# Separate work orders for the engines, halved rope tables and another load order in a two-layer transformer kernel

**Trace summary.** The page is one execution under the profiler, slowest core; times in us unless marked ns, Lnnn a source line. Parts: engine busy times, 40 slices in busy tenths (PEclk is TensorE's granted clock), DMA queues, the critical chain, the costliest instruction groups (busy, mean ns, idle before and its releaser), DMA issues.

```text
span 164.1 us, 5467 instructions; the slowest of 8 cores (158.5 to 164.1 us)
## 1 busy us (share of the span) xinstructions
PE 134.7 (82%) x2255; PEld 89.5 (55%) x2255; DVE 120.6 (73%) x341; ACT 85.5 (52%) x193; POOL 82.9 (51%) x131
## 2 busy tenths in 40 slices
PE   7369978758998997799698498769999997998950
PEld 2045435445676785578586385524876764763100
DVE  1025889996767577999999987988995844685643
ACT  3011575676354443475575388848995543723300
POOL 1279399995496947355745638740400111535320
PEclk9956999985899999999999999999999999999555
DMA  6899800000000000000000000000000000000001
GB/s 109 230 233 396 306 26 0 6 2 4 6 4 4 0 4 0 4 0 0 0 4 2 0 4 0 0 4 0 6 4 6 4 4 0 4 0 20 15 1 32
DMA packets 2748, 5.92 MB, mean 36 GB/s; under 512 B 410, under 2 KB 1690, under 8 KB 2460
## 3 DMA queue, kind: packets, MB, share of 16 engines
...
...
## 4 chain that ended last, share of the span: by engine, by line
PE 44%; DVE 32%; issue 8%; ACT 8%; DMA 4%; POOL 2%; DVEq 0%; SPq 0%
PE banks L744 5%; PE banks L583 5%; DVE nrm L926 4%; DMA xin<-x_dram 4%; DVE maxima L981 4%; PE banks L544 4%; PE banks L607 4%; DVE acc L1114 3%; DVE moe_hidden L1103 3%; PE banks L610 3%; DVE k_blocks L972 2%; PE banks L753 2%; PE banks L742 2%; ACT k_q_rows L767 2%; PE banks L459 2%
## 5 line engine op out<-in xcount | busy, mean ns | idle before, releaser
L981 DVE TENSOR_REDUCE maxima<-banks 128x3 f32<-128x480 f32 (+2 forms) x44 | 25.3, 609 | 5.7 <-PE banks L556 4.8
L836 ACT ACTIVATE probs<-banks 128x512 f32<-128x512 f32 (+1 forms) x36 | 20.3, 584 | 16.4 <-PE banks L588 16.1
L1248 POOL TENSOR_TENSOR moe_hidden_pair<-moe_hidden,moe_hidden_pair 128x512 f16<-128x512 f32 x16 | 18.3, 1157 | 11.2 <-ACT moe_hidden_pair L767 11.2
L1201 POOL TENSOR_SCALAR ve<-mv 128x2 f32<-128x2 f32 (+1 forms) x16 | 3.1, 194 | 38.4 <-DVE mv L1020 27.1
L544 PE MATMUL banks<-k_blocks,k_q_rows 96*32 96x480 f16 (+3 forms) x224 | 16.8, 330 | 2.9 <-DVE maxima L981 2.1
L607 PE MATMUL banks<-probs,v_blocks 128*32 128x128 f32 (+3 forms) x448 | 15.6, 239 | 0.0
L610 PE MATMUL banks<-probs,in_small 128*32 128x128 f32 (+3 forms) x304 | 15.1, 269 | 0.0
L583 PE MATMUL banks<-k_q_rows,k_blocks 104*128 104x128 f16 (+3 forms) x224 | 14.4, 203 | 0.6 <-ACT k_q_rows L767 0.5
L767 ACT ACTIVATE k_q_rows<-banks 96x512 f16<-96x512 f32 (+1 forms) x20 | 11.3, 587 | 6.8 <-PE banks L565 4.0
L583 PEld LDWEIGHTS banks<-k_q_rows,k_blocks 104*128 104x128 f16 x224 | 11.0, 100 | 6.6 <-issue 4.2
L686 PE MATMUL banks<-ft_pair,m_pair 128*128 128x256 f16 x96 | 12.5, 273 | 2.2 <-DVE moe_hidden L1103 2.2
...
## 6 DMA issues: line engine op xcount, KB each, us to landing
...
in_rope<-w_rope ACTq DMA_DIRECT2D x1, 512.0 KB, 6.2
in_we<-w_we SPq DMA_DIRECT2D x1, 512.0 KB, 15.6
...
in_front<-w_front SPq DMA_DIRECT2D x1, 322.0 KB, 8.2
...
xin<-x_dram SPq DMA_DIRECT2D x2, 128.0 KB, 4.9
```

Of the source, the lines that this page charges most:

```text
L836: act.activation(probs[:, n_fill % 3, 0:n], bank(2 + n_fill % 2)[:, 0:n], ACT.Exp, scale=SCALE).then_inc(s_exp, 1)
L981: dve.tensor_reduce(mx[:, J, heads[0]:heads[0] + n], bank(n_fill % 2)[:, 0:wide * n].rearrange("p (a b) -> p a b", a=n), AX.X, ALU.max).th ...
L1248: pool.tensor_tensor(hp[:, u % 2, 1], hs[:, u % 2], hp[:, u % 2, 0], ALU.subtract).then_inc(s_hlo, 1)
```

**Old kernel.**

| what | before |
|---|---|
| median of 3 runs | 165.05 us (164.55 to 166.97) |
| the profiled execution's own time | 166.0 us |
| its span on the slowest core (core 2) | 164.1 us |
| spans of the 8 cores | 158.5 to 164.1 us |
| mean granted clock of the cores | 0.921 to 0.986 |

**Reference program.**

```python
x = x + L0_attn(layernorm(x))    # out = h + ffn(layernorm(h)), h = y + attention(layernorm(y) * g + b), with rope
x = x + L0_moe(layernorm(x))     # silu experts 128 -> 256 -> 128, top 2 of 8
x = x + L1_attn(layernorm(x))    # window 128, plus softmax over keys at stride 128, @ w_out.T + b_out
x = x + L1_moe(layernorm(x))     # linear experts 128 -> 128 with bias, top 2 of 8
...
q = apply_rope(q, cos, sin); k = apply_rope(k, cos, sin)
mask = (j <= i) & (i - j <= WINDOW_PER_SIDE)
probs = softmax(where(mask, q @ k * scale, -inf))
```

**Modification.** The one list is replaced by four, one for each engine, and the order in each is new throughout. VectorE normalizes the first half of the tokens ahead of the statistics of the second. ScalarE's `begin`, an Exp that stood first, stands behind `features(0,1)`; GpSimd's `clear_v` stands ahead of `rstd(0,0)`. The filler matmuls go from 29 to 20. The rope table is loaded as two tables, one for each half of the tokens; the second half of x moves from SyncE's queue to ScalarE's, between rope0 and identh, and `front` comes second in SyncE's queue. `ffn_up(0,0)` gets a wait of its own for the last maximum of tile 3, since its banks are no longer protected by the common order.

```diff
-ORDER = """
-    begin warm(0) half_stats(0,0) half_aggr(0,0) half_stats(0,1) half_aggr(0,1) rstd(0,0) rstd(0,1) norm(0,0)
-    turn_half(0,0) warm(1) features(0,0) base(0) project(0,0) rope_k(0) rope_q(0) rope(0,0) rope(0,1) high_k(0)
-    low_k(0) high_q(0) base(1) low_q(0) warm(2) spread(0,0,0) spread(0,0,1) norm(0,1) spread(0,0,2) warm(3)
...
+PE_ORDER = """
+    warm(0) turn_half(0,0) warm(1) project(0,0) warm(2) spread(0,0,0) spread(0,0,1) spread(0,0,2) warm(3)
+    spread(0,0,3) turn_half(0,1) v(0,0) max(0,0,0) max(0,0,1) max(0,0,2) max(0,0,3) project(0,1) max_rows(0,0)
+    max(0,1,0) max(0,1,1) exp(0,0,0) exp(0,0,1) max(0,1,2) exp(0,0,2) spread(0,1,0) spread(0,1,1) spread(0,1,2)
...
+ACT_ORDER = """
+    features(0,0) high_k(0) high_q(0) rows_act(0,0,0) rows_act(0,0,2) rows_act(0,0,3) blocks_act(0,0,2) v_place(0,0)
+    features(0,1) begin high_k(1) max_rows(0,0) high_q(1) exp(0,0,0) exp(0,0,1) exp(0,0,2) rows_act(0,1,0)
+    rows_act(0,1,2) blocks_act(0,1,1) rows_act(0,1,3) blocks_act(0,1,2) max_rows(0,1) v_place(0,1) exp(0,1,0)
...
+DVE_ORDER = """
+    begin half_stats(0,0) half_aggr(0,0) norm(0,0) half_stats(0,1) half_aggr(0,1) rope_k(0) rope(0,0) rope_q(0)
+    rope(0,1) low_k(0) low_q(0) norm(0,1) rows_dve(0,0,1) blocks_dve(0,0,0) blocks_dve(0,0,1) max(0,0,0) max(0,0,1)
...
+POOL_ORDER = """
+    begin clear_v rstd(0,0) base(0) rstd(0,1) blocks_pool(0,0,3) base(1) split_we(0) split_m2(0) blocks_pool(0,1,3)
+    split_m2(1) split_m2(2) rstd_tile(1,0) split_m2(3) rstd_tile(1,1) split_m1(0) split_m1(1) split_m1(2) rstd(2,0)
+    rstd_tile(1,2) split_m1(3) rstd_tile(1,3) hidden_low(0,0) hidden_low(0,1) split_we(1) hidden_low(0,2)
...
-SCHEDULE = list(steps_of(ORDER))
+ORDERS = {"PE": list(steps_of(PE_ORDER)), "ACT": list(steps_of(ACT_ORDER)), "DVE": list(steps_of(DVE_ORDER)),
+          "POOL": list(steps_of(POOL_ORDER))}
 PICKS = 6
-FILLS = [s[1:] for s in SCHEDULE if s[0] == "exp"]
+FILLS = [s[1:] for s in ORDERS["ACT"] if s[0] == "exp"]
 
 
 def numbered():
 
-    seen, number = {}, {}
-    for name, *args in SCHEDULE:
-        seen[name] = seen.get(name, 0) + 1
-        number[(name, *args)] = seen[name]
+    number = {}
+    for steps in ORDERS.values():
+        seen = {}
+        for step in steps:
+            seen[step[0]] = seen.get(step[0], 0) + 1
+            assert number.setdefault(step, seen[step[0]]) == seen[step[0]], step
     return number
 
 
@@ -195,7 +214,7 @@
 
 def picks_done(k, i, n):
 
...
-def run(steps):
-
-    for name, *args in SCHEDULE:
-        if name in steps:
-            steps[name](*args)
+def run(engine, steps):
+
+    for name, *args in ORDERS[engine]:
+        steps[name](*args)
...
-        cos_sin = IN["rope"][:].rearrange("p (a t) -> p a t", a=2)
+        cos_sin = [IN[f"rope{H}"][:].rearrange("p (a t) -> p a t", a=2) for H in range(2)]
...
-        WARM = (10, 2, 12, 2, 3)
+        WARM = (10, 2, 8, 0, 0)
...
-            for H in range(2):
-                sp.dma_start(xin[:, til(H)], x_v[:, til(H)]).then_inc(s_xin[H], 16)
+            sp.dma_start(xin[:, til(0)], x_v[:, til(0)]).then_inc(s_xin[0], 16)
             load("front")
...
                 pe.wait_ge(s_ft_t, done("features_tile", 0, 2 * H + 1))
+                if H == 0 and m == 0:
+                    pe.wait_ge(s_mdone, done("max", 0, 3, len(MAX_FILLS[3]) - 1))
                 if H == 1 and m == 2:
...
-            run({"warm": warm, "turn_half": turn_half, "project": project, "spread": spread, "v": v, "max": max_,
+            run("PE", {"warm": warm, "turn_half": turn_half, "project": project, "spread": spread, "v": v, "max": max_,
...
-            for n in ("ident", "rope", "identh"):
-                act.dma_start(IN[n][:], src[n]).then_inc(s_in[n], 16)
+            act.dma_start(IN["ident"][:], src["ident"]).then_inc(s_in["ident"], 16)
+            act.dma_start(IN["rope0"][:], src["rope0"]).then_inc(s_in["rope0"], 16)
+            act.dma_start(xin[:, til(1)], x_v[:, til(1)]).then_inc(s_xin[1], 16)
+            act.dma_start(IN["identh"][:], src["identh"]).then_inc(s_in["identh"], 16)
+            act.dma_start(IN["rope1"][:], src["rope1"]).then_inc(s_in["rope1"], 16)
...
-                dve.wait_ge(s_in["rope"], 16)
+                dve.wait_ge(s_in[f"rope{H}"], 16)
                 dve.wait_ge(s_kproj, done("project", 0, H))
-                d.mark(dve.tensor_tensor(rope_t[:, 0:2, tok(H)], pair(5), cos_sin[:, :, tok(H)], ALU.mult), "rope_k", H)
+                d.mark(dve.tensor_tensor(rope_t[:, 0:2, tok(H)], pair(5), cos_sin[H], ALU.mult), "rope_k", H)
 
             def rope_q(H):
                 dve.wait_ge(s_qproj, done("project", 0, H))
-                d.mark(dve.tensor_tensor(rope_t[:, 2:4, tok(H)], pair(6), cos_sin[:, :, tok(H)], ALU.mult), "rope_q", H)
+                d.mark(dve.tensor_tensor(rope_t[:, 2:4, tok(H)], pair(6), cos_sin[H], ALU.mult), "rope_q", H)
...
-        "rope": side(np.cos(ang[d // 2].astype(np.float64)).astype(f32),
-                     (np.sin(ang[d // 2].astype(np.float64)) * sign).astype(f32)),
+        **{f"rope{H}": side(cos[:, TH * H:TH * (H + 1)], sin[:, TH * H:TH * (H + 1)]) for H in range(2)},
```

More of the change, by code:

```diff
@@ L78 @@
          for tiles, _, _ in EXP[J]] for J in range(NJ)]
-ORDER = """
-    begin warm(0) half_stats(0,0) half_aggr(0,0) half_stats(0,1) half_aggr(0,1) rstd(0,0) rstd(0,1) norm(0,0)
-    turn_half(0,0) warm(1) features(0,0) base(0) project(0,0) rope_k(0) rope_q(0) rope(0,0) rope(0,1) high_k(0)
-    low_k(0) high_q(0) base(1) low_q(0) warm(2) spread(0,0,0) spread(0,0,1) norm(0,1) spread(0,0,2) warm(3)
[L89 to L148, removed]
-    tile_stats(4,1) tile_aggr(4,1) gate_exp(1,0) pv(1,2,2) pv(1,2,3) exp(1,3,0) pv(1,2,4) rstd_tile(4,1)
-    norm_tile(4,1) recip(1,2) turn_tile(4,1) features_tile(1,1) expert(0,1) weighed(0,5) divide(1,2)
-    weighed(0,4) exp(1,3,1) weighed(0,7) logits(1) peak(1,1) shift(1,1) pick(1,1,0) last_low(1) gate_exp(1,1)
-    weighed(0,6) joined(0,4) pick(1,1,1) pick(1,1,2) exp(1,3,2) pick(1,1,3) pick(1,1,4) out(1,2) pick(1,1,5)
-    joined(0,5) pv(1,3,0) exp(1,3,3) joined(0,6) residual(1,2) joined(0,7) tile_stats(4,2) tile_aggr(4,2)
-    rstd_tile(4,2) pv(1,3,1) gated(0,0) gated(0,1) exp(1,3,4) gated(0,2) pv(1,3,2) pv(1,3,3) norm_tile(4,2)
-    pv(1,3,4) recip(1,3) turn_tile(4,2) features_tile(1,2) divide(1,3) gated(0,3) last_low(2) logits(2)
-    peak(1,2) shift(1,2) pick(1,2,0) out(1,3) residual(1,3) expert(1,0) expert(1,1) tile_stats(4,3)
-    tile_aggr(4,3) rstd_tile(4,3) pick(1,2,1) pick(1,2,2) pick(1,2,3) pick(1,2,4) weighed(1,4) weighed(1,6)
-    norm_tile(4,3) joined(1,4) pick(1,2,5) turn_tile(4,3) features_tile(1,3) logits(3) gate_exp(1,2) last_low(3)
-    weighed(1,5) weighed(1,7) peak(1,3) shift(1,3) pick(1,3,0) expert(2,0) pick(1,3,1) pick(1,3,2) expert(2,1)
-    joined(1,5) pick(1,3,3) gate_exp(1,3) pick(1,3,4) pick(1,3,5) weighed(2,4) joined(1,6) joined(1,7)
-    gated(1,0) weighed(2,5) expert(3,0) weighed(2,6) gated(1,1) weighed(2,7) gated(1,2) joined(2,4) joined(2,5)
-    joined(2,6) gated(1,3) gated(3,0) expert(3,1) gated(3,4) gated(3,1) gated(3,5) joined(2,7) gated(2,0)
-    gated(3,2) gated(2,1) gated(3,3) gated(3,6) gated(2,2) gated(3,7) gated(3,8) gated(2,3)
@@ new lines @@
+PE_ORDER = """
+    warm(0) turn_half(0,0) warm(1) project(0,0) warm(2) spread(0,0,0) spread(0,0,1) spread(0,0,2) warm(3)
+    spread(0,0,3) turn_half(0,1) v(0,0) max(0,0,0) max(0,0,1) max(0,0,2) max(0,0,3) project(0,1) max_rows(0,0)
+    max(0,1,0) max(0,1,1) exp(0,0,0) exp(0,0,1) max(0,1,2) exp(0,0,2) spread(0,1,0) spread(0,1,1) spread(0,1,2)
+    max(0,1,3) pv(0,0,0) max(0,1,4) spread(0,1,3) max(0,1,5) pv(0,0,1) pv(0,0,2) v(0,1) max(0,2,0) max(0,2,1)
+    max_rows(0,1) out(0,0) max(0,2,2) exp(0,1,0) max(0,2,3) max(0,2,4) exp(0,1,1) max(0,2,5) exp(0,1,2) pv(0,1,0)
+    max(0,3,0) max(0,3,1) pv(0,1,1) exp(0,1,3) exp(0,1,4) pv(0,1,2) pv(0,1,3) max_rows(0,2) pv(0,1,4) turn_tile(1,0)
+    max(0,3,2) max(0,3,3) exp(0,2,0) exp(0,2,1) out(0,1) exp(0,2,2) max(0,3,4) pv(0,2,0) pv(0,2,1) max(0,3,5)
+    exp(0,2,3) exp(0,2,4) turn_tile(1,1) pv(0,2,2) ffn_up(0,0) ffn_up(0,1) ffn_up(0,2) max_rows(0,3) pv(0,2,3)
+    pv(0,2,4) exp(0,3,0) ffn_down(0) exp(0,3,1) out(0,2) exp(0,3,2) pv(0,3,0) exp(0,3,3) exp(0,3,4) pv(0,3,1)
+    pv(0,3,2) pv(0,3,3) pv(0,3,4) turn_half(2,0) warm(4) turn_tile(1,2) route_logits(0) out(0,3) moe_up(0,0)
+    moe_up(0,1) moe_up(0,2) turn_tile(1,3) moe_up(0,3) ffn_up(1,0) ffn_up(1,1) ffn_up(1,2) moe_down(0,0) moe_down(0,1)
+    ffn_down(1) moe_up(0,4) moe_up(0,5) moe_down(0,2) moe_down(0,3) moe_up(0,6) moe_up(0,7) turn_half(2,1)
+    moe_down(0,4) route_logits(1) moe_down(0,5) moe_up(1,0) moe_up(1,1) moe_down(0,6) moe_down(0,7) moe_up(1,2)
+    moe_up(1,3) moe_down(1,0) moe_down(1,1) moe_up(1,4) moe_up(1,5) turn_half(3,0) project(1,0) moe_down(1,2)
+    moe_down(1,3) moe_up(1,6) moe_up(1,7) spread(1,0,0) spread(1,0,1) moe_down(1,4) spread(1,0,2) moe_down(1,5)
```

(31 more changed lines are left out.)

47 lines of the change are left out of this document (43 added, 4 removed).

**Estimate beforehand.** The prediction took the start as bound by a pipeline-filling chain, later stages by TensorE and VectorE. From 165.05 us it took 3.7 for the start and 0.8 for reordering: 160.5 us, range 157.0 to 164.3.

**Effect.** The kernel now needs 6.8% less time.

The changed kernel takes 154.54 us (median of 4 runs, 153.54 to 154.99); the kernel before takes 166.01 in the same comparison (164.55 to 167.21). The ratio is 0.932, 95% interval 0.921 to 0.942: 6.8% faster, 11.5 us of medians. The profiled execution took 154.9 us, its slowest cores (0 and 4) 151.9.

The account below looks back on a forecast made before the run.

Parts of the forecast that it names:

- the term put at 0.8: Reordering in the TensorE- and VectorE-bound stages behind the start: 0.8 us gain, with either sign possible.
- The bound on the reordering: Later stages, bound by TensorE and VectorE: a new order can win little more than 4.2 us of idle time.
- three stretches: TensorE busy 23.65 of 25.00 us (37 to 62), 21.23 of 23.00 (107 to 130); VectorE 26.91 of 28.00 (68 to 96).
- The start, forecast at 3.7 us: Pipeline-filling chain: earlier features take 3.2 us off, faster projections about 1 us, against perhaps 0.5; net 3.7 us.
- the weights would land near 7: Loads at the start: weights, second in their queue beside half-size rope rows, land near 7 us instead of 9.9.
- the features start at 7: Start: first normalization about 5.6, transposed by 6.7, features at about 7 us instead of 10.28.
- a table load as a risk: Start, ScalarE: its table load may recur; no size given.
- the clock would stay up: Projections: TensorE idles about 1 us instead of 4.2; matmul pairs take 0.59 instead of 1.06, about 1 us on the path.
- The 0.5 us for x's second half: Start: x's second half comes behind rope0, its statistics ahead of rope_k(0) on VectorE; perhaps 0.5 us lost.
- The strongest counter-case: Weights or x's second half land near 9 to 10 us, TensorE's queue gets head waits: start's 1 us lost again, 165.
- The rival cause: Theory B of the experiments: the gain is VectorE time formerly lost to GpSimd hold-ups, 14.4 us a core before, 7.5 after; no chance given.

**Why the prediction was wrong.**

The forecast was 160.5 us, faster; 154.54 was measured, below its range. The direction was right; both terms of the sum were mis-sized, in opposite directions: 3.7 us were expected of the start and 0.8 of the reordering behind it. With the new loads and the new order of the start alone the kernel takes 165.6 us against 165.4 before; everything else brings it to 154.5, so the term put at 0.8 is worth about 11.

**The cause of the gain.** The new orders removed waits of TensorE in two places: before the first expert and in the tail. The new order on all engines up to the first expert, with GpSimd's whole new order, takes 158.5 us against 165.4 before (6.9 us); giving back the old order of the tail alone costs 4.9 us. The two make 11.8, where 11.5 was measured. In the first place TensorE's idle time between the first maximum and the first expert matmul fell from 7.5 to 4.2 us. The new lists owe most of that to VectorE: moving, in the changed kernel, tile 1's residual, statistics and normalization behind tile 3's last maxima, and nothing else, costs 3.2 us (157.76), with one new wait of TensorE of 2.3 us. (The kernel before, with another order on TensorE, had no wait over 1.17 us in that stage, so the 3.2 us are the price in the new lists.) In the tail of the kernel before TensorE waited once for 1.11 us and once for 0.44 us on every core; now no wait is longer than 0.4. With the old tail in the changed kernel about 2.3 us are order and waits by the one core that kept its clock (24.5 us against 22.2). The rest is put down to TensorE's low clock: it came in the tail on 7 of 8 cores of that kernel, behind a wait of 1.54 us, on 18 of 32 cores of the four kernels with the old tail and waits of 1.11 and 0.44 us, and on none of 16 in the two kernels without a wait over 0.4 us. Which single exchange in the tail does it wasn't tried.

**The bound on the reordering failed.** It said that three stretches with 4.2 us of idle time on their busiest engine hold nearly all that a new order can win, and gave it 0.8 us. TensorE had 29.4 us of idle time in a span of 164.1, and the bound left out the start of attention, the step into the experts and the whole tail. The stages won 1.1 us in attention 0, 3.6 in the first feed-forward, 0.9 in the experts and 5.5 in the tail, and lost 1.6 in attention 1. Nor does a busy TensorE do only needed work at full speed: its busy time fell by 6.7 us (the slowest core of each) without a matmul of the computation gone. Two us of that are nine fillers fewer (9.84 to 7.85 us of fillers). Most of the rest is the clock by an estimate: up to the end of the last expert that core spent 20.1 us at the low level before and 10.2 after, and in the tail before a core with 6.5 us of it took 28.7 us where one without took 25.8, thus 0.45 us for each, 4.4 in all.

**The start, forecast at 3.7 us, gave 1.5 to the first maximum and, alone, nothing in the time.** With the loads and the new order of the start alone the kernel took 165.6 us against 165.4; only its median core gained, 2.6 us of span (159.3 against 161.9 over all executions), which the low clock of the slowest cores hid. How much of it is in the 11.5 us stays open. That the weights would land near 7 held on the core shown (7.06; median of the cores 7.7). That the features start at 7 did not: ScalarE's first function now needs its table behind the wait for the weights, 1.28 us, and starts at 8.35 (median 9.0, against 10.4 before). The forecast named a table load as a risk, without a price. A kernel with the load back at the front wasn't tried. The Trainium skill, "ScalarE: Activation LUTs", section "What ACT_TABLE_LOAD costs", gives about 1283 ns for the load; the trace agrees with 1.28. That the clock would stay up failed: a pair of projection matmuls took 1.06 us after as before, behind 2.25 us of waiting for the features. The 0.5 us for x's second half wasn't needed: it landed at 9.18 instead of 8.18, but behind its statistics VectorE still waited for the projections, 1.27 us on this core and 0.4 to 2.1 on six others; on one it didn't wait.

**The strongest counter-case** had late loads and new waits at the head of TensorE's queue. The weights came in time, and x's second half came at 9.18 without harm. Waits of TensorE do decide, but the old order had more of them.

**The rival cause** was that VectorE gained by fewer hold-ups behind GpSimd, which fell from 14.4 to 7.5 us a core. It doesn't carry the gain: the experts, where the hold-ups fell by 2.6 us (6.4 to 3.8), became 0.9 us shorter, while the first feed-forward and the tail, with 0.9 us less of them each, became 3.6 and 5.5 us shorter; the late residual cost 3.2 us with fewer hold-ups (6.9); the old tail cost 4.9 us with 0.4 more. What they add wasn't measured alone; in attention 0, where they fell by about 1.6 us and the stage by 1.1, a part may be theirs.
